# Sandwich block on one core: batch 0 prepared first, its first loads among the stores of batch 1, two buffers of a whole piece, keys and queries counted apart

**Trace summary.** The page is one execution under the profiler, slowest core; times in us unless marked ns, Lnnn a source line. Parts: engine busy times, 40 slices in busy tenths (PEclk is TensorE's granted clock), DMA queues, the critical chain, the costliest instruction groups (busy, mean ns, idle before and its releaser), DMA issues. The chain is left out here.

```text
span 1400.8 us, 24995 instructions
## 1 busy us (share of the span) xinstructions
PE 1326.1 (95%) x7554; PEld 829.2 (59%) x7554; DVE 753.5 (54%) x1444; ACT 755.2 (54%) x1021; POOL 190.3 (14%) x364
## 2 busy tenths in 40 slices
PE   6997899999999999999499999999999999999996
PEld 3664233333332333333388888888888888888885
DVE  6995063737373734243673562846628366383623
ACT  4675799999999999999231221312223122221311
POOL 3665022213030312111000000000000000000000
PEclk9998899999999999999699999999999999999998
DMA  6667544434343434230210010100101000010000
GB/s 192 236 212 247 170 118 123 115 120 112 119 117 112 122 107 113 76 96 6 62 52 1 1 46 0 45 0 4 41 0 45 0 15 30 0 45 0 15 1 18
DMA packets 78811, 102.76 MB, mean 73 GB/s; under 512 B 13729, under 2 KB 52513, under 8 KB 77345
## 3 DMA queue, kind: packets, MB, share of 16 engines
q1 hardware_dynamic: 77680, 100.75, 23.9%
q10 hardware_dynamic: 1072, 1.31, 0.3%
HBM read 68.45 MB, written 33.55 MB: 73 GB/s over the span
## 5 line engine op out<-in xcount | busy, mean ns | idle before, releaser
L971 ACT ACTIVATE probs<-psum 128x1024 f32<-128x1024 f32 (+1 forms) x576 | 507.3, 1017 | 26.3 <-PE psum L997 23.6
L1016 PE MATMUL psum<-probs,V 128*32 128x512 f32 (+3 forms) x2560 | 329.6, 547 | 0.0
L997 PEld LDWEIGHTS psum<-QT,KT 64*128 64x128 f32 x1280 | 112.3, 188 | 261.4 <-ACT probs L971 216.4
L997 PE MATMUL psum<-QT,KT 64*128 64x512 f32 (+3 forms) x1280 | 225.2, 424 | 28.1 <-DMA QT<-qk_parts 20.4
L1490 ACT ACTIVATE temp<-psum,S_scales 128x512 f32<-128x512 f32 x128 | 86.6, 688 | 293.5 <-PE psum L1416 293.0
L1416 PE MATMUL psum<-ha_s,Wr 128*128 128x512 f32 x1024 | 240.7, 396 | 0.0
L1416 PE MATMUL psum<-hb_s,Wr 128*128 128x512 f32 x1024 | 240.3, 395 | 0.0
L1416 PEld LDWEIGHTS psum<-ha_s,Wr 128*128 128x128 f32 x1024 | 192.9, 188 | 45.0
L1416 PEld LDWEIGHTS psum<-hb_s,Wr 128*128 128x128 f32 x1024 | 192.0, 188 | 45.2
L946 POOL TENSOR_SCALAR_AFFINE_SELECT probs<-probs 128x256 f32<-128x256 f32 (+1 forms) x288 | 111.4, 406 | 423.4 <-ACT probs L971 420.8
L1060 DVE COPY o_sb<-psum 128x512 f32<-128x512 f32 x32 | 22.0, 688 | 265.0 <-PE psum L1016 265.0
(11 more groups left out here) (86 smaller groups left out, 905.6 us busy)
## 6 DMA issues: line engine op xcount, KB each, us to landing
KT<-qk_parts SPq DMA_DIRECT2D x256, 64.0 KB, 2.3
QT<-qk_parts SPq DMA_DIRECT2D x256, 64.0 KB, 2.3
staged<-wffn SPq DMA_DIRECT2D x11, 1024.0 KB, 5.1
v_all<-vst SPq DMA_DIRECT2D x16, 512.0 KB, 4.0
qk_parts<-hi SPq DMA_DIRECT2D x32, 256.0 KB, 2.5
qk_parts<-lo SPq DMA_DIRECT2D x32, 256.0 KB, 3.1
V<-v_all SPq DMA_DIRECT2D x32, 256.0 KB, 3.0
X<-x SPq DMA_DIRECT2D x8, 512.0 KB, 7.9
```

The lines of the kernel that those rows point to most:

```text
L971: nc.scalar.activation(probs[i % NPB][:, 0:n], p_s[i % NSB][:, 0:n], ACT.Exp).then_inc(probs_ready, 1)
L997: ins = pe.matmul(p_s[i % NSB][:, n * QW + c:n * QW + c + w], KT[rows, h // 2, kb * P:(kb + 1) * P], QT[rows, h // 2, qt * QW + q0:qt * QW ...
L1016: ins = pe.matmul(p_o[order % 2][h * STRIP:(h + 1) * STRIP, q0:q0 + w], V[:, kb, h, :], probs[i % NPB][:, n * QW + c:n * QW + c + w], star ...
```

**Timings so far.**

| before | |
|---|---|
| median of 3 runs | 1403.52 us (1402.28 to 1405.36) |
| profiled execution | 1402.53 us, span 1400.8 us |
| TensorE matmul busy | 1326.1 us (95%) |
| ScalarE busy | 755.2 us (54%) |
| ScalarE exponentials (L971) | 576 in 507.3 us, idle before them 26.3 us, of that 23.6 us until scores of TensorE (L997) |
| loads KT, QT from qk_parts | 256 each, 64.0 KB, 2.3 us from issue to landing |
| granted TensorE clock, 60 to 118 us | 0.97 |
| granted TensorE clock, 118 to 132 us | 0.92 |
| granted TensorE clock, 132 to 142 us | 0.50 |

**Computes.**

```python
def attn(x, Wq, Wk, Wv, Wo, q_norm_w, k_norm_w):
    q, k, v = (heads(x @ W) for W in (Wq, Wk, Wv))          # 2, 16, 2048, 16
    q = rope(rmsnorm(q, q_norm_w)); k = rope(rmsnorm(k, k_norm_w))
    a = softmax(causal(q @ k.T / sqrt(16)))
    return merge(a @ v) @ Wo

def ffn(x):
    h = silu(x @ w1.T * s1) * (x @ w2.T * s2)
    h = gelu(h @ h1.T * t1); h = gelu(h @ h2.T * t2)
    return h @ w3.T * s3

x = x + layernorm(attn(layernorm(x)))
x = x + layernorm(ffn(layernorm(x)))
```

**Patch.** Batch 0 is prepared first. `hi` and `lo` hold two whole pieces (`vst` did so before); a piece is stored once, when its four tiles are done, and no longer in halves, and a buffer is written again after the stores of the piece before the last. `X` moves to the place where `probs` will lie. The loads of batch 0's four pieces for the first round are issued behind the stores of its last piece and of the first three pieces of batch 1. Keys and queries of a piece count on semaphores of their own, 8 loads each; scores wait for the keys of a piece at their first use, and for the queries of a piece where it becomes the query piece. The two last copies into `hi` come one group later among the exponentials.

```diff
--- before
+++ after
...
         g = Shared()
         g.ctx = top
         g.passed = top.enter_context(nc.semaphore("passed"))
-        g.kq_in = [top.enter_context(nc.semaphore(f"kq_in{i}")) for i in range(NQT)]
+        g.k_in = [top.enter_context(nc.semaphore(f"k_in{i}")) for i in range(NQT)]
+        g.q_in = [top.enter_context(nc.semaphore(f"q_in{i}")) for i in range(NQT)]
         g.wo_in = top.enter_context(nc.semaphore("wo_in"))
         g.v_in = [top.enter_context(nc.semaphore(f"v_in{i}")) for i in range(NQT)]
         g.psum = top.enter_context(nc.psum_tensor("psum", [P, 8 * QW], F32))
...
         g.den = work("den", [P, QW])
         g.o_norm = [work(f"o_norm{i}", [P, QW]) for i in range(2)]
         g.staged = work("staged", [P, W_CHUNK])
+        probs_at = work.at
         g.probs = [work(f"probs{i}", [P, 2 * QW]) for i in range(NPB)]
 
 
...
         g.xs = after("xs", [P, 2, DC, QW], F32R)
         g.xfT = after("xfT", [P, DC, QW])
 
-        first = prep(nc, g, Arena(nc, weights_at), work_at, Arena(nc, work.at), x, wq, wk, wv, qw, kw, cos, sin,
+        first = prep(nc, g, Arena(nc, weights_at), work_at, Arena(nc, probs_at), Arena(nc, work.at), x, wq, wk, wv, qw, kw, cos, sin,
                      qk_parts, v_all)
         heads = attention(nc, g, x, wo, wffn, w1s, w2s, h1s, h2s, w3s, qk_parts, v_all, attn_t, first)
         with nc.Block() as block:
...
         ffn(nc, g, after, Arena(nc, weights_at), wo, wffn, x, qk_parts, v_all, neg_max, attn_t, out)
 
 
-def prep(nc, g, low, low_end, high, x, wq, wk, wv, qw, kw, cos, sin, qk_parts, v_all):
+def prep(nc, g, low, low_end, middle, high, x, wq, wk, wv, qw, kw, cos, sin, qk_parts, v_all):
 
 
     ident, passed, bank = g.ident, g.passed, g.bank
...
     def sem(name):
         return ctx.enter_context(nc.semaphore(name + "_p"))
 
-    hi = low("hi", [P, 2, 4, 2 * P], F32R)
-    lo = low("lo", [P, 2, 4, 2 * P], F32R)
-    X = low("X", [P, NPIECE * TG, D])
+    hi = low("hi", [P, 2, 4, QW], F32R)
+    lo = low("lo", [P, 2, 4, QW], F32R)
+    X = middle("X", [P, NPIECE * TG, D])
     W = low("W", [P, DC, 3 * D])
     T1 = low("T1", [P, TPB, 2, HD])
     T2 = low("T2", [P, TPB, 2, HD])
...
     rc = low("rc", [P, 2, 2 * D])
     rd = low("rd", [P, 2, 2 * D])
     assert low.at <= low_end
-    vst = [high(f"vst{i}", [P, 2, H // QH, 2, QH * STRIP]) for i in range(2)]
+    vst = [high(f"vst{i}", [P, H // QH, TG, QH * STRIP]) for i in range(2)]
     C = high("C", [P, TPB, HD // 2])
     S = high("S", [P, TPB, HD // 2])
     nw = high("nw", [P, 2, HD])
...
     hi_ready = sem("hi_ready")
     lo_ready = sem("lo_ready")
     parts_out = [sem(f"parts_out{i}") for i in range(2)]
-    v_out = [[sem(f"v_out{i}{s}") for s in range(2)] for i in range(2)]
+    v_out = [sem(f"v_out{i}") for i in range(2)]
     g.parts_out, g.v_out = parts_out, v_out
     NTILE = NPIECE * TG
     half = HD // 2
...
         return NQT - 1 - it % NQT
 
     def batch_of(it):
-        return B - 1 - it // NQT
+        return it // NQT
 
     xv = x.rearrange("(n j p) d -> n p j d", j=TG, p=P)
 
...
         for it in range(2, NPIECE):
             load_x(it)
 
-        def store_v(it, s):
-            keys = piece_of(it) * KPQ + 2 * s
+        def store_v(it):
+            keys = slice(piece_of(it) * KPQ, (piece_of(it) + 1) * KPQ)
             units = slice(batch_of(it) * H // QH, (batch_of(it) + 1) * H // QH)
-            wait(sp, v_out[it % 2][s], it // 2 * 16)
-            sp.wait_ge(v_ready, at(it, TG, 2 * s + 2))
-            sp.dma_start(v_all[units].rearrange("u p k e -> p u k e")[:, :, keys:keys + 2],
-                         vst[it % 2][:, s]).then_inc(v_out[it % 2][s], 16)
-
-        def store_parts(it, s):
-            keys = piece_of(it) * KPQ + 2 * s
-            wait(sp, parts_out[s], it * 64)
+            sp.wait_ge(v_ready, at(it, TG, TG))
+            sp.dma_start(v_all[units].rearrange("u p k e -> p u k e")[:, :, keys],
+                         vst[it % 2][:]).then_inc(v_out[it % 2], 16)
+
+        def store_parts(it):
             for part, (buf, ready) in enumerate(((hi, hi_ready), (lo, lo_ready))):
-                sp.wait_ge(ready, at(it, TG, 2 * s + 2))
+                sp.wait_ge(ready, at(it, TG, TG))
                 for qk in range(2):
                     dst = qk_parts[part, qk, batch_of(it)].rearrange("(c p) t -> p c t", p=P)[
-                        :, :, keys * P:(keys + 2) * P]
-                    sp.dma_start(dst, buf[:, s, 2 * qk:2 * qk + 2, :].bitcast(F32)).then_inc(parts_out[s], 16)
+                        :, :, piece_of(it) * QW:(piece_of(it) + 1) * QW]
+                    sp.dma_start(dst, buf[:, it % 2, 2 * qk:2 * qk + 2, :].bitcast(F32)).then_inc(parts_out[it % 2], 16)
 
         def load(it):
 
-            sp.wait_ge(parts_out[1], (it + 1) * 64)
-            sp.wait_ge(v_out[it % 2][1], (it // 2 + 1) * 16)
-            load_pair_piece(sp, qk_parts, g.QT, g.KT, 0, piece_of(it), g.kq_in[piece_of(it)])
+            sp.wait_ge(parts_out[it % 2], (it // 2 + 1) * 64)
+            sp.wait_ge(v_out[it % 2], (it // 2 + 1) * 16)
+            load_pair_piece(sp, qk_parts, g.QT, g.KT, 0, piece_of(it), g.q_in[piece_of(it)], g.k_in[piece_of(it)])
             load_v_piece(sp, v_all, g.V, 0, piece_of(it), g.v_in[piece_of(it)])
 
         for it in range(NPIECE):
-            store_v(it, 0)
-            if it > NQT:
-                load(it - 1)
-            store_parts(it, 0)
-            store_v(it, 1)
-            store_parts(it, 1)
-        sp.wait_ge(parts_out[0], NPIECE * 64)
-        sp.wait_ge(v_out[(NPIECE - 1) % 2][0], NPIECE // 2 * 16)
-        load(NPIECE - 1)
+            store_v(it)
+            store_parts(it)
+            if it >= NQT - 1 and it < NPIECE - 1:
+                load(it - NQT + 1)
 
     def gpsimd(pool):
         pool.memset(ident[:], 0.0).then_inc(ident_ready, 1)
...
                                ALU.mult).then_inc(rd_ready, 1)
 
     def put_hi(act, n):
-        s, it, h = n % 2, n // TG, n % TG // 2
+        s, it, j = n % 2, n // TG, n % TG
         act.wait_ge(tq_ready, n + 1)
-        wait(act, parts_out[h], it * 64)
-        nc.scalar.copy(hi[:, h, :, s * P:(s + 1) * P], p_tq[s]).then_inc(hi_ready, 1)
+        wait(act, parts_out[it % 2], it // 2 * 64)
+        nc.scalar.copy(hi[:, it % 2, :, j * P:(j + 1) * P], p_tq[s]).then_inc(hi_ready, 1)
 
     def scalar(act):
         def group_std(n):
...
             act.wait_ge(qkv_ready, n + 1)
             wait(act, ms_ready, n - 1)
             nc.scalar.activation(sq[:, s, :], p_qk[s], ACT.Square).then_inc(sq_ready, 1)
-            wait(act, v_out[it % 2][j // 2], it // 2 * 16)
-            nc.scalar.copy(vst[it % 2][:, j // 2, :, s].rearrange("p u (h e) -> p u h e", e=STRIP)[:, :, :, 0:HD],
+            wait(act, v_out[it % 2], it // 2 * 16)
+            nc.scalar.copy(vst[it % 2][:, :, j].rearrange("p u (h e) -> p u h e", e=STRIP)[:, :, :, 0:HD],
                            p_v[s].rearrange("p (u h e) -> p u h e", h=QH, e=HD)).then_inc(v_ready, 1)
             if n == 0:
                 group_std(1)
...
         factors(1)
 
         def put_lo(n):
-            s, it, h = n % 2, n // TG, n % TG // 2
+            s, it, j = n % 2, n // TG, n % TG
             dve.wait_ge(hi_ready, n + 1)
-            wait(dve, parts_out[h], it * 64)
-            nc.vector.tensor_tensor(lo[:, h, :, s * P:(s + 1) * P], p_tq[s],
-                                    hi[:, h, :, s * P:(s + 1) * P].bitcast(F32),
+            wait(dve, parts_out[it % 2], it // 2 * 64)
+            nc.vector.tensor_tensor(lo[:, it % 2, :, j * P:(j + 1) * P], p_tq[s],
+                                    hi[:, it % 2, :, j * P:(j + 1) * P].bitcast(F32),
                                     ALU.subtract).then_inc(lo_ready, 1)
 
         for n in range(NTILE):
...
             sp.dma_start(dst, src).then_inc(landed, 16)
 
 
-def load_pair_piece(sp, qk_parts, QT, KT, u, piece, landed):
+def load_pair_piece(sp, qk_parts, QT, KT, u, piece, q_in, k_in):
 
     b, quad = u // (H // QH), u % (H // QH)
     for side, rows in ((1, (0, 1, 0, 1)), (0, (0, 0, 1, 1))):
...
                     quad, half, :, :, piece * QW:(piece + 1) * QW]
                 row = half * PARTS + r * HD
                 dst = (QT, KT)[side][row:row + HD, :, piece * QW:(piece + 1) * QW].bitcast(F32)
-                sp.dma_start(dst, src).then_inc(landed, 16)
+                sp.dma_start(dst, src).then_inc((q_in, k_in)[side], 16)
 
 
 def load_shift(sp, neg_max, QT, u, piece, landed):
...
 
 def attention(nc, g, x, wo, wffn, w1s, w2s, h1s, h2s, w3s, qk_parts, v_all, attn_t, prepared):
 
-    QT, KT, V, kq_in, v_in, passed, bank = g.QT, g.KT, g.V, g.kq_in, g.v_in, g.passed, g.bank
+    QT, KT, V, q_in, k_in, v_in, passed, bank = g.QT, g.KT, g.V, g.q_in, g.k_in, g.v_in, g.passed, g.bank
     ctx = g.ctx
 
     def sem(name):
...
     rden_ready = sem("rden_ready")
     o_ready = sem("o_ready")
     o_out = [sem(f"o_out{i}") for i in range(2)]
```

(12 more changed lines are left out.)

**Predicted.** Bounds: in the preparation, ScalarE's waits for stores before hi; in the attention, ScalarE's exponentials, with TensorE waiting for loads. Terms 11 + 5 + 14 = 30 us, perhaps 1 or 2 more, gave 1372 us, between 1364 and 1382.

**Effect.** Faster: a run takes 2.3% less time than it did.

The kernel after takes 1370.26 us (1369.68 to 1373.81, 4 runs) against 1402.9 us of the kernel before, run beside it: a ratio of 0.9769, 95% interval 0.9751 to 0.9788. Its profiled execution took 1370.28 us, with a span of 1368.6 us.

What follows compares the result with a forecast made beforehand.

Steps and rivals of the forecast that it cites:

- The waits once a round: Attention after the first round: TensorE's seven other waits for loads, 15.3 us together, of which 14 should go.
- its reading of one row: Wait ending at 230.24: key issues end at 223.84, TensorE stopped at 227.14, so separately counted keys are in about 1 us ahead.
- The preparation: ScalarE's copies into hi no longer stall for stores: 3.67 + 5.63 us, plus 1.8 us of slow projections, 11 us.
- the term put at 5.63: Preparation: ScalarE's second stall before its copy into hi, 5.63 us at 130.76, goes.
- the first stall and the slow matmuls behind it: Preparation: 3.67 us stall before hi at 111.01 goes, and 1.8 us where four projections ran in 3.65 us, not 1.88.
- the stores of two pieces back are long done: Preparation: with second buffers, a copy into hi or lo waits only for stores two pieces back, already finished.
- all four pieces of batch 0 are in before the attention begins: Loads issued between batch 1's stores all land before attention, so the first round's 5.10 us wait at 161.50 goes.
- The first round: Start of attention: the 5.10 us wait at 161.50 for the piece loaded last goes, counted as 5 us.
- the sum of the first two parts: Preparation's 11 us and the first round's 5 us, added as separate gains within the 30 us.

**Why the prediction was right in its time, and where it was wrong.**

The forecast was 1372 us, between 1364 and 1382; measured were 1370.26. The main cause is the split of the semaphore: with the scores waiting for keys and queries together again, the changed kernel takes 1389.19 us, 18.9 more, and with the split alone, keys and queries counted apart and nothing else changed, the kernel before takes 1382.56 us instead of 1403.33 (ratio 0.9841, 0.9808 to 0.9874). The remaining 14 us, from 1403.33 to 1389.19, belong to the new order and the second buffers together, with the stores of whole pieces that came with them.

- The waits once a round were put at 15.3 us, of which 14 should go, since keys are issued ahead of queries and only keys are wanted at that point. Between the traces 13.90 us went after the first round, and 13.87 us with the split alone. This step held, and so did its reading of one row: eight issues of keys ended about 3 us before TensorE stopped, the eight of queries after it. That the size came out at 14 is in part luck, since two things that the forecast did not count nearly cancel. Where the granted clock stayed at 1.00 behind a wait of 2.57 us, the round lost 1.96 us, less than the wait; where it fell behind a wait of 2.52, the round lost 3.11, more than the wait (last section). With keys and queries waited for together again, the changed kernel lost 18.3 us in the same rounds, (651.30 - 185.60) - (633.19 - 185.83), so waiting together has no fixed price of 14.
- The preparation was put at 11 us: stalls of 3.67 and 5.63 us before the copy into `hi`, and 1.8 us of slow matmuls behind the first. The scores began 11.67 us earlier, but not by those terms alone. At the end of the preparation the gap from the last projections to the first scores shrank from 133.00 - 126.45 = 6.55 us to 121.33 - 119.50 = 1.83, so 4.72 us came from the term put at 5.63; a stall of 0.91 us is left. Another 1.76 us came before any store was late: the fourth tile of the preparation began at 23.68 us and not at 25.44, mostly since the four projections of queries and keys in the third tile took 1.96 us and not 3.40. That is luck: the kernel before with the split alone, whose preparation is unchanged, has the faster ones too (1.95 us). So 11.67 - 4.72 - 1.76 = 5.19 us are left for the first stall and the slow matmuls behind it, put at 5.47.
- That the stores of two pieces back are long done when a buffer is written again was wrong. A turn of loads and stores in SP's queue takes 16.3 us against 13 for a piece, with the DMA share at 0.94 to 1.03, so each piece's stores come later than the last one's. The two buffers are just enough: copies wait 0.91 and 0.84 us for stores near the end.
- That all four pieces of batch 0 are in before the attention begins was wrong as well: the loads of the last are issued between 126.17 and 136.20 us, behind first scores at 121.33. It costs nothing, because that piece is wanted some 23 us after the first scores. The first round was put at 5 us and gave 7.34: the 5.10 us of the wait itself, and most of the rest from slow scores behind it, at a granted clock of 0.50 from 161.5 to 167 us in the trace of before.
- The step that failed in kind is the sum of the first two parts, which let each wait count by itself. With the second buffers alone, stored in halves as before, the kernel takes 1401.77 us (ratio 0.9991, 0.9975 to 1.0007): its scores begin 9.85 us earlier, and the first round then waits 10.97 us for a piece that SP's queue cannot bring sooner. With the order alone, batch 0 first and its loads behind the stores, it takes 1399.97 us (0.9971, 0.9951 to 0.9991): the first round has no wait, but `hi` waits 11.0 us for stores behind the loads in its trace. The buffers take ScalarE off the late queue, the order takes the first round off it, and only with both, and with stores of whole pieces, did the start of the attention and what follows move together. The sum came out right because the change has both.

The Trainium skill, in DMA: Bandwidth & Descriptors, section "Issuing engines are not separate DMA queues", says that starting copies from several engines saves only the time to initiate them, which is usually small beside the copy. Here it is a fifth of the copy, and it adds up: eight loads took 3.69 us of SP's queue where it was free, 0.46 us each against 2.3 us to land, and up to 6.39 us at a DMA share of 0.94. With keys issued first, that cost sets them 3.7 us or more ahead of the queries.

What stays open: whether stores of 512 tokens at once matter by themselves was not tried, nor the order and the buffers with stores of half pieces. When the changed kernel waits for keys and queries together, its seven waits in the later rounds are 17.70 us long, against 15.3 before; why they are longer is not settled.

**To carry to other kernels.**

Where several loads share one semaphore, look in the timeline for the order in which they are issued and for what the consumer needs first: a semaphore for each need was worth some 19 us here, with no load made faster. Before waits on one queue are added up, ask whether the queue that ends them is behind: an earlier start then only waits longer at the next thing that this queue brings. A backlog can be met by a deeper buffer ahead of it and by moving what is needed first to its front, and it may take both.

**What the runs showed of the hardware.**

- A wait of TensorE can cost the kernel more than its length, or less. In the trace of before, the waits for queries that end at 296.08 and 363.19 us are 2.52 and 2.57 us long. Three rows of ScalarE, each at the 68th exponential of a round, show what the two rounds took:

```profile
271.36 23.40 ACT L971 ACTIVATE probs<-psum 128x1024 f32<-128x1024 f32 x26 [0.35 <-PE psum L997]
...
338.41 23.41 ACT L971 ACTIVATE probs<-psum 128x1024 f32<-128x1024 f32 x26 [0.35 <-PE psum L997]
...
404.31 23.43 ACT L971 ACTIVATE probs<-psum 128x1024 f32<-128x1024 f32 x26 [0.34 <-PE psum L997]
```

The first took 338.41 - 271.36 = 67.05 us, the second 404.31 - 338.41 = 65.90, and a round of the kernel after, without a wait, 249.77 - 185.83 = 63.94. So one wait cost 3.11 us and the other 1.96. The windows behind them, whose last three columns are the granted clock, the DMA share and GB/s, show the two levels of the granted clock, 0.50 (1.2 GHz) and 1.00 (2.4 GHz):

```profile
297.00:299.00 2.00, 2.00 (x10) 0.50 (x4) 0.00 (x0) 1.55 (x2) 0.00 (x0) 0.50 0.59 135
```

```profile
363.00:370.00 7.00, 6.81 (x49) 2.03 (x49) 0.00 (x0) 6.28 (x7) 0.00 (x0) 1.00 0.60 196
```

With the new order alone, the clock stayed low for longer behind a wait of 2.52 us, and four score matmuls took 1.22 us (at 294.47) where the four behind the first wait above took 0.72, just before the clock fell:

```profile
294.00:300.00 6.00, 5.53 (x24) 1.40 (x24) 0.00 (x0) 3.62 (x4) 0.00 (x0) 0.50 0.71 239
```

- The third tile of the preparation shows both levels too. Its rows before and then after, with the idle time of TensorE ahead of them; the granted clock from 20 to 24 us was 0.57 and 1.00:

```profile
20.39 0.69 PE L574 MATMUL psum<-ident,xn 128*128 128x128 f32 x2 [2.49 <-ACT xn L447]
20.90 3.40 PE L596 MATMUL psum<-W,xnT 128*128 128x512 f32 x4
```

```profile
20.08 0.44 PE L568 MATMUL psum<-ident,xn 128*128 128x128 f32 x2 [1.31 <-ACT xn L441]
20.58 1.96 PE L590 MATMUL psum<-W,xnT 128*128 128x512 f32 x4
```

The four projections also took 3.60 us with the order alone and 3.16 with the second buffers alone, behind 2.24 and 1.92 us of idle time, and 1.95 with the split alone and with the split taken back, behind 1.20 and 1.32. The preparation is the same with the split alone as before, so what differs there is not the program of this stretch. The Trainium skill, in TensorE: Matmul & The Clock Gate, section "Part 1: The HAM clock gate", says that the number of matmuls at the low clock varies between runs of one kernel. The six traces, one for each kernel, fit this, with 1.2 to 1.65 us between the two outcomes.
- The kernel before took 1400.11 to 1409.44 us in 19 runs, the one after, without such waits, 1369.68 to 1373.81 in 4. The longer runs have the lower mean clock (0.968 at 1409.44 us, 0.978 at 1400.17). That the clock behind the waits makes the wider spread is not shown: with the second buffers alone, which leaves nine such waits, 10 runs stayed within 1401.26 to 1403.40 us.
